# Routed expert rows scattered to their final slot inside the block loop, and read back as plain tiles

### What does this kernel compute?

```python
x_b = xn @ b_w.T + b_b                        # scanned over time to h_all
scan_out = h_all @ c_w.T + c_b
weights, indices = _gate(xn, gate_w)          # 4 of 16 experts for each token
c = zeros((T, 16)).at[arange(T)[:, None], indices].add(weights)
h1 = einsum('td,edi->tei', xn, w1)
h3 = einsum('td,edi->tei', xn, w3)
y = einsum('tei,eid,te->td', silu(h1) * h3, w2, c)
z = silu(xn @ ws1) * (xn @ ws3) @ ws2
out = x + scan_out + (y + z)
```

### Which lines change?

Each choice k of token t gets a fixed slot k*2048 + t in `yd`, which now has 4*2048 rows. The table that lists a token row for each place of the sorted list now carries that slot; `inv`, the token row, is the slot modulo 2048, and `sidx`, the target, is the slot, with padding places sent out of bounds so that they are not written. In the block loop GpSimd scatters `ye` with an indirect transfer in place of SyncE's plain store, and `ye` has four buffers. The end reads, on ScalarE's queue, one plain tile of 128 x 4 x 1024 elements (1 MB) for each token block in place of four gathers, up to nine ahead in place of six. The operations in the table's code change too. Its core:

```diff
     w2d = dram("w2d", [2048, 4096], BF16)
-    yd = dram("yd", [NB * 128, D], BF16)
+    yd = dram("yd", [4 * T, D], BF16)
...
         se = [sb(f"se{i}", 120 + i, 512) for i in range(2)]
-        ye = [sb(f"ye{i}", 122 + 2 * i, 1024) for i in range(3)]
+        ye = [sb(f"ye{i}", 122 + 2 * i if i < 3 else 195, 1024) for i in range(4)]
         cw = sb("cws", 160.5, 8192)
-        rw = [[sb(f"rw{i}_{j}", (128 + 8 * i if i < 3 else 8 + 8 * i) + 2 * j, 1024) for j in range(4)] for i in range(6)]
+        rw = [sb(f"rw{i}", (128, 136, 144, 32, 40, 48, 24, 152, 56)[i], 4096) for i in range(9)]
         bt = [sb(f"bt{i}", 179 + 4 * i if i < 4 else 199.25 if i == 4 else 76 + 4 * i if i < 11 else 4 * i - 44, 1024, F32)
...
                     e.wait_ge(bss[i].s, bss[i].at(8 + i))
-                for n in range(NB):
-                    b = n % LANES * LROWS + n // LANES
+                for n in (40, 44, 48, 52, 56):
+                    e.wait_ge(dv.s, dv.at("ye", n))
+                    bt_load((n - 40) // 4)
+                for n in range(NB - 4, NB - 1):
                     e.wait_ge(ac.s, ac.at("ye", n))
                     e.wait_ge(dv.s, dv.at("ye", n))
-                    yds[n % 3].up(e.dma_start(out=yd[b * 128:(b + 1) * 128, :], in_=ye[n % 3][:, :]), n)
-                    if n in (40, 44, 48, 52, 56):
-                        bt_load((n - 40) // 4)
-                    if NB - 4 <= n < NB - 1:
-                        for blk in range(4 * (n - NB) + 21, min(4 * (n - NB) + 25, 16)):
-                            bt_load(blk)
+                    for blk in range(4 * (n - NB) + 21, min(4 * (n - NB) + 25, 16)):
+                        bt_load(blk)
                 for blk in range(16):
...
                 last_row = e.to_reg(2047)
+                last_slot = e.to_reg(4 * T - 1)
...
+                def rows_out(n):
+
+                    b = n % LANES * LROWS + n // LANES
+                    e.wait_ge(ac.s, ac.at("ye", n))
+                    e.wait_ge(dv.s, dv.at("ye", n))
+                    yds[n % 4].up(e.indirect_dma_start(
+                        out=yd[:, :], out_offset=bass.IndirectOffsetOnAxis(ap=sidx[:, b:b + 1], axis=0),
+                        in_=ye[n % 4][:, :], in_offset=None, bounds_check=last_slot, oob_is_err=False), n)
+
                 e.wait_ge(cbl.s, cbl.at(0))
...
                         weights2(n + 3)
+                    if n:
+                        rows_out(n - 1)
                     if n in (8, 16, 24, 32):
...
                         cast_load(cwl, cw[:, j * 2048:(j + 1) * 2048], dI["cw"][:, j * 2048:(j + 1) * 2048], j)
-
-
-                e.wait_ge(pe.s, pe.at("y", NB - 1))
-                for i in range(3):
-                    e.wait_ge(yds[i].s, yds[i].at(max(n for n in range(NB) if n % 3 == i)))
-                for blk in range(16):
-                    if blk >= 6:
-                        e.wait_ge(pe.s, pe.at("out", blk - 6, 1))
-                    for k in range(4):
-                        rwl[blk % 6][k // 2].up(e.indirect_dma_start(
-                            out=rw[blk % 6][k][:, :], out_offset=None, in_=yd[:, :],
-                            in_offset=bass.IndirectOffsetOnAxis(ap=gidx[:, 4 * blk + k:4 * blk + k + 1], axis=0)), blk, k)
+                rows_out(NB - 1)
...
                     e.wait_ge(pe.s, pe.at("y", n))
-                    if n >= 3:
-                        e.wait_ge(yds[n % 3].s, yds[n % 3].at(n - 3))
-                    ac.up(e.activation(ye[n % 3][:, 0:512], PS[6][:, :], AF.Copy, scale=wrow[:, b:b + 1]), "ye", n)
+                    if n >= 4:
+                        e.wait_ge(yds[n % 4].s, yds[n % 4].at(n - 4))
+                    ac.up(e.activation(ye[n % 4][:, 0:512], PS[6][:, :], AF.Copy, scale=wrow[:, b:b + 1]), "ye", n)
...
                 y_out(NB - 1)
+
+                for n in range(NB - 4, NB):
+                    e.wait_ge(yds[n % 4].s, yds[n % 4].at(n))
+                slots = yd.rearrange("(k b p) d -> b p k d", k=4, p=128)
+                for blk in range(16):
+                    i = blk % 9
+                    if blk >= 9:
+                        e.wait_ge(pe.s, pe.at("out", blk - 9, 1))
+                    rwl[i].up(e.dma_start(out=rw[i][:, :].rearrange("p (k d) -> p k d", k=4), in_=slots[blk]), blk)
...
                     settle()
-                    dv.up(e.tensor_scalar(part(0), oq, vec[:, PIX:PIX + 1], None, OP.mult), "op", b)
-                    dv.up(e.tensor_scalar(part(1), oq, float(b), None, OP.mult), "oi", b)
+                    dv.up(e.tensor_scalar(part(0), oq, vec[:, PONE:PONE + 1], None, OP.mult), "op", b)
+                    dv.up(e.scalar_tensor_tensor(part(1), per(iot[:, 236:240], 80), float(b), oq, OP.add, OP.mult), "oi", b)
                     dv.up(e.tensor_tensor(part(2), oq, per(wkb[:, f], 80), OP.mult), "owh", b)
...
                     settle()
-                    dv.up(e.scalar_tensor_tensor(inv[:, :], rt[:, 592:672], 128.0, rt[:, 512:592], OP.mult, OP.add), "inv")
-                    dv.up(e.tensor_tensor(wrow[:, :], rt[:, 672:752], rt[:, 752:832], OP.add), "tables")
+                    slot, pad = rt[:, 832:912], rt[:, 912:992]
+                    dv.up(e.scalar_tensor_tensor(slot, rt[:, 592:672], 128.0, rt[:, 512:592], OP.mult, OP.add), "slot")
+                    dv.up(e.tensor_tensor(wrow[:, :], rt[:, 672:752], rt[:, 752:832], OP.add), "wrow")
+                    settle()
+                    dv.up(e.tensor_scalar(pad, slot, 0.0, vec[:, OOB:OOB + 1], OP.is_equal, OP.mult), "pad")
+                    dv.up(e.tensor_scalar(inv[:, :], slot, -1.0, 0.0, OP.add, OP.max), "row")
+                    settle()
+                    dv.up(e.scalar_tensor_tensor(sidx[:, :], slot, -1.0, pad, OP.add, OP.add), "sidx")
+                    dv.up(e.tensor_scalar(inv[:, :], inv[:, :], 2047, None, OP.bitwise_and), "tables")
...
                 def add_rows(blk):
-                    for k in (1, 3):
-                        e.wait_ge(rwl[blk % 6][k // 2].s, rwl[blk % 6][k // 2].at(blk, k))
+                    e.wait_ge(rwl[blk % 9].s, rwl[blk % 9].at(blk))
                     for h in range(2):
                         for k in range(4):
-                            inst = mm(PS[(2 * blk + h) % 8][:, :], identb[:, :], rw[blk % 6][k][:, h * 512:(h + 1) * 512],
+                            inst = mm(PS[(2 * blk + h) % 8][:, :], identb[:, :], rw[blk % 9][:, k * 1024 + h * 512:k * 1024 + (h + 1) * 512],
                                       False, k == 3)
```

More of the change, by code:

```diff
@@ L68, in _prep @@
         col(ins["L0_attn_D"]), col(ins["L1_attn_log_lambda"]), col(ins["L1_attn_b_b"]),
-        np.arange(128, dtype=f).reshape(128, 1), np.full((128, 1), 1e-5, f)], axis=1)
+        np.arange(128, dtype=f).reshape(128, 1), np.full((128, 1), 1e-5, f),
+        np.arange(1, 129, dtype=f).reshape(128, 1), 16384 + np.arange(128, dtype=f).reshape(128, 1)], axis=1)
     w["cb"] = ins["L1_attn_c_b"].reshape(1, 1024)
@@ L78, in _prep @@
     io[:, 232:236] = np.arange(4, 0, -1)
+    io[:, 236:240] = np.arange(4) * 16.0
     w["iota"] = io
@@ L150, in emit_program @@
         b2 = sb("b2s", 203.625, 1024)
-        vec = sb("vecs", 205.625, 28, F32)
+        vec = sb("vecs", 205.625, 30, F32)
         cst = sb("cst", 205.75, 48, F32)
@@ L247, in emit_program @@
         gidx = sb("gidx", 178.5, 64, I32)
+        sidx = sb("sidx", 178.5, 80, I32)
         RT = {"lg": 0, "sc": 256, "ms": 512, "t": 768, "oh": 1024, "wk": 2048, "m": 2112, "v": 2128, "g": 2144,
@@ L293, in emit_program @@
         xgl = sigs("xg_landed", 8)
-        yds = sigs("y_stored", 3)
+        yds = sigs("y_scattered", 4)
         cwl = sig("cw_landed", 16)
-        rwl = [sigs(f"rw{i}_landed", 2) for i in range(6)]
+        rwl = sigs("rows_landed", 9)
         btl = sigs("base_landed", 16)
         ots = sig("out_stored", 16)
-        BDT, ALG, DSK, LLM, BBI, PIX, EPS = 0, 1, 2, 10, 18, 26, 27
+        BDT, ALG, DSK, LLM, BBI, PIX, EPS, PONE, OOB = 0, 1, 2, 10, 18, 26, 27, 28, 29
         NRT, LAM, OML, OMB, TM1, TM8 = 0, 1, 9, 17, 25, 28
@@ L1416, in y_out @@
                     e.wait_ge(pe.s, pe.at("y", n))
-                    if n >= 3:
-                        e.wait_ge(yds[n % 3].s, yds[n % 3].at(n - 3))
-                    dv.up(e.tensor_scalar(ye[n % 3][:, 512:1024], PS[7][:, :], wrow[:, b:b + 1], None, OP.mult), "ye", n)
+                    if n >= 4:
+                        e.wait_ge(yds[n % 4].s, yds[n % 4].at(n - 4))
+                    dv.up(e.tensor_scalar(ye[n % 4][:, 512:1024], PS[7][:, :], wrow[:, b:b + 1], None, OP.mult), "ye", n)
                 xg_out(0)
```

### What did one profiled run look like?

How to read it: one execution, slowest core, us unless ns; L and a number is a source line. 1 busy time by engine, 2 the same in 40 slices (tenths; PEclk the granted TensorE clock), 3 DMA queues, 4 the chain that set the end, 5 groups by cost and what they waited for, 6 DMA issues and landing times.

```text
span 1954.7 us, 28772 instructions; the slowest of 8 cores (1925.1 to 1954.7 us)
## 1 busy us (share of the span) xinstructions
PE 1822.3 (93%) x9350; PEld 867.7 (44%) x9533; DVE 899.7 (46%) x1636; ACT 415.3 (21%) x637; POOL 521.7 (27%) x646
## 2 busy tenths in 40 slices
PE   5888999998999999999999999996999999999858
PEld 2444444443444444444444444442455555555423
DVE  4456555554522455555522496542344444444212
ACT  3443122222211122222210331100122222222100
POOL 1025021121100011111100212044555554553263
PEclk9999999999999999999999999998999999999979
DMA  9684376699968578878777999979866686683777
GB/s 208 132 212 161 101 122 108 94 137 128 121 169 169 116 123 123 126 118 125 104 170 151 156 116 147 113 224 312 285 200 198 185 284 213 145 281 95 251 213 234
DMA packets 121854, 325.87 MB, mean 167 GB/s; under 512 B 37808, under 2 KB 38192, under 8 KB 116464
## 3 DMA queue, kind: packets, MB, share of 16 engines
q0 software_dynamic: 76960, 216.45, 58.9%
q1 hardware_dynamic: 42448, 103.38, 15.9%
q10 hardware_dynamic: 2304, 4.20, 0.6%
HBM read 567.00 MB, written 112.98 MB: 348 GB/s over the span
## 4 chain that ended last, share of the span: by engine, by line
PE 84%; DMA 7%; DVE 3%; issue 2%; another core or an unknown queue 2%; ACT 1%; POOL 1%; SPq 0%; DVEq 0%; ACTq 0%; POOLq 0%
PE ps L1453 78%; DMA based<-xz 3%; PE ps L1457 3%; PE ps L1856 2%; DMA strm<-strm 2%; PE ps L1880 1%; DMA w13s<-w13d,widx 1%; DMA yd<-ye 0%; DMA xt<-x 0%; PE ps L1703 0%; ACT xn L653 0%; DMA xz<-x1d 0%; ACT xd L727 0%; DVE lnst L860 0%
## 5 line engine op out<-in xcount | busy, mean ns | idle before, releaser
L1453 PE MATMUL ps<-xta,strm 128*128 128x512 bf16 x2006 | 481.2, 380 | 10.3 <-DMA strm<-strm 6.9
L1453 PEld LDWEIGHTS ps<-xta,strm 128*128 128x128 bf16 x2048 | 200.4, 98 | 250.9 <-issue 11.5
L1453 PE MATMUL ps<-w13s,xgt 128*128 128x512 bf16 x1237 | 297.1, 383 | 6.4 <-DMA w13s<-w13d,widx 4.0
L1105 DVE TENSOR_TENSOR qt<-ps,wbc 128x512 bf16<-128x512 f32 x256 | 177.0, 692 | 203.1 <-PE ps L1457 158.4
L758 ACT ACTIVATE sil<-ps 128x512 bf16<-128x512 f32 x256 | 152.8, 597 | 459.5 <-PE ps L1457 243.8
L1453 PE MATMUL ps<-wds,act 128*128 128x512 bf16 x1001 | 225.6, 381 | 1.5 <-DVE act L1113 0.3
L488 POOL DMA_DIRECT2D strm<-strm x128 | 68.0, 538 | 561.9 <-PE ps L1453 520.2
L1453 PEld LDWEIGHTS ps<-w13s,xgt 128*128 128x128 bf16 x1264 | 117.8, 99 | 120.2 <-issue 9.7
L1453 PEld LDWEIGHTS ps<-wds,act 128*128 128x128 bf16 x1024 | 99.1, 98 | 116.9 <-issue 3.0
L1453 PE MATMUL ps<-w2s,aet 128*128 128x512 bf16 x606 | 147.9, 379 | 2.9 <-DVE aet L1438 1.6
L1110 DVE TENSOR_TENSOR mt<-qt,sil 128x512 bf16<-128x512 bf16 x256 | 109.0, 426 | 63.6 <-DVE qt L1105 32.9
(11 more groups left out here) (242 smaller groups left out, 1991.7 us busy)
## 6 DMA issues: line engine op xcount, KB each, us to landing
strm<-strm POOLq DMA_DIRECT2D x128, 304.0 KB, 6.8
w13d<-w POOLq DMA_DIRECT2D x64, 512.0 KB, 9.6
yd<-ye SPq DMA_DIRECT2D x79, 256.0 KB
w2d<-w POOLq DMA_DIRECT2D x32, 512.0 KB, 67.8
xt<-x SPq DMA_DIRECT2D x22, 512.0 KB, 16.0
xf<-xad SPq DMA_DIRECT2D x16, 512.0 KB, 4.6
wds<-wd POOLq DMA_DIRECT2D x32, 256.0 KB, 8.5
x1d<-xf SPq DMA_DIRECT2D x16, 512.0 KB, 5.3
```

The lines of the kernel that those rows point to most:

```text
L1105: dv.up(e.tensor_tensor(qt[s][:, :], PS[2 + b][:, :], wbc[s][:, t], OP.mult), f"q{s + 1}", u, g)
L1453: return e.matmul(dst, lhsT, rhs, start=start, stop=stop)
```

### How fast was the old version?

| | us |
|---|---|
| median of 3 executions | 1961.49 |
| all executions | 1960.57, 1961.49, 2234.81 |
| span of the profiled execution, slowest core | 1954.7 |
| spans of its cores | 1925.1 to 1954.7 |

### Faster or slower?

Run time went up by 2.1%.

The changed kernel is slower: the ratio to the kernel before is 1.0207, 95% interval 1.0165 to 1.0249, some 40 us on 1962.06 us. (Its executions were 1998.85, 2011.52, 2254.19 and 2388.12 us; in the last two the cores of one die ran at a lower clock, so the ratio rests on the first two.) The profiled execution took 1998.85 us, with a span of 1997.3 us.

A forecast was written before the change was run, and what follows sets the result against it. TensorE was taken to bound the blocks, at no added cost, and transfers the end: 25.2 MB in 93 us from 1841 us, ending near 1934 us. With the last store, 18 to 20 us saved: 1942 us, 8 in 10 between 1922 and 1964.

The forecast's parts named there:

- Four take 5.2 of the 5.85 us, so it fits. I expect no cost there.: Expert blocks: GpSimd's three indirect transfers of about 1 us become four, with about 0.3 us between two; no cost expected.
- The scatter is queued behind weights needed no later than the row buffer.: Expert blocks: a block's scatter queues behind a later block's weights, needed no later than the freed row buffer; no cost.
- The strongest way to the other side: Expert blocks: late weights cost 0.6 us in each of 79, 47 us, less 19 at the end: 1990 us; slower by over 2%: 0.07.
- The stop of 22.49 us: Middle of the end, 32 gathers outstanding: most of the 32 us between 103 and 71 us of matmuls; not all comes back.
- 18 to 20 us saved: The end, from 1829.5 to 1951.7 us: transfers end near 1934 us, after TensorE's 1919 us; with the last store, 1942 us.
- the 270 GB/s that I assumed: The end: rate that larger plain reads might reach, so that 25.2 MB from 1841 us take 93 us.
- The 227 GB/s from which I started: The end before the change: average rate at which rows and outputs ran in this stretch.
- the 25.2 MB of my sum: The end: transfers that stay, 16.8 MB of rows in and 8.4 MB of output.

### Why was the prediction wrong?

I predicted 1942 us, a gain of about 1%; the kernel became 2.1% slower (1.0165 to 1.0249). The main cause of that is the fourth indirect transfer that GpSimd issues in each expert block. On the four cores of one die it makes TensorE's completion signals late (on the slowest core by up to 3.8 us in the middle of the loop), so that VectorE and ScalarE start late and TensorE then waits for them. The blocks there take 521 to 562 us in place of 479 to 486 us; on the other die they take 476 to 479 us. With the scatter replaced by a plain store in block order (which leaves out the placing by token) and the new end kept, the kernel took 1926.43 us, 0.983 of the time before.

- **"Four take 5.2 of the 5.85 us, so it fits. I expect no cost there."** This is the step that failed. The prediction took the fourth transfer to be free, because four issues fit in GpSimd's time. They did fit: on core 0 TensorE stayed busy for 400 of 400 us with four indirect transfers a block. But that judged the transfer only by GpSimd's own time, and TensorE's signals were late. With the scatter kept and the row gather made plain the time was 1925.25 us and no core lost; with a plain store for the scatter and an extra 64 KB gather on GpSimd it was 2001.56 us, with a third of the signals late on one die. A full GpSimd is not the cause: with the scatter kept, the row gather made plain and a 0.96 us memset in its place on GpSimd, the time was 1924.82 us.
- **The scatter is queued behind weights needed no later than the row buffer.** It held: the weights were waited for 4.3 us in all of the slowest core's blocks, and no freed row buffer shows among TensorE's waits.
- **The strongest way to the other side: a late GpSimd, late weights, 47 us in the blocks.** The prediction gave this little weight. The place and the culprit were right and the size was a little over half of the worst core's 82.8 us, but the mechanism was not: the wait was for VectorE, which had not been told that TensorE was done.
- **The stop of 22.49 us is TensorE waiting while 32 gathers are outstanding.** I tied it to the gathers being outstanding. On that core the products had ended 16 us before VectorE started; it was the same lateness of signals, and the slower die's own. The spans by core of the kernel before stood at 1952.6 us on one die and 1926.1 us on the other, in the middle; the prediction asked why the end was slow, and not why on one die only. The four cores without it had an end of 97 to 101 us, not 120 to 128 us, with the same gathers issued at the same pace. That was the evidence, ahead of the result, that dense indirect transfers cost one die something that another gets free.
- **"18 to 20 us saved" at the end, as transfers bind before TensorE does.** The term was mis-sized and its limit was wrong: the end fell by 34.3 us on the slowest cores, and to 87 to 89 us on all, and TensorE sets it, with 5.34 us for 24 matmuls to the last. The transfers moved at 302 GB/s, not the 270 GB/s that I assumed. The 227 GB/s from which I started is an average over a stretch with the stop in it, and it counts all 28.54 MB and not only the 25.2 MB of my sum: on core 5 of the kernel before, where the signals were on time, the same gathers ran at 299 GB/s. From the last product to the first matmul on the rows it took 15.2 us, 3.4 us less than before: 7.08 us for the last scatter and 6.24 us for the first tile.

Of the 34 us, about 10 are the end itself (97 to 101 us before on the die whose signals were on time, 87 to 89 us after). The rest is put down to the held signals and to the lower clock after them: on core 2 the granted clock was 0.74 from 1880 to 1900 us, and the first 24 matmuls after the stop took 7.62 us, not 5.34 us. The change took the held signals out of the end and put them into the blocks, where there are 79 chances for them.

Two things stay open. Why only one die shows it: it was cores 0 to 3 in the kernel before and in the kernel with a plain store and an extra gather, cores 4 to 7 in the changed kernel. And what holds the signals. In all eight traces (before, after and six trial kernels) the die with late signals is the one on which the trace also lacks records of TensorE's semaphore updates (34 to 59 of 1558 in cores 4 to 7 of the changed kernel, 0 to 10 in the others), so the recording of the trace may take part in it. Missing records alone bring no loss: with the scatter kept and the row gather made plain, 84 to 102 of 1558 were missing on cores 0 to 3 and at most 3% of the signals there were late. The core spans of every execution here are on record, so none is known to have run without the recording, and nothing separates the two further. Nor is it settled whether the count in 5.85 us matters or the pause between indirect transfers: with a plain transfer as the fourth there was a pause of 1.28 us and no loss.

The Trainium skill, page "TensorE: Matmul & The Clock Gate", section "The cost: per-tile semaphore tail", says that completion increments of matmuls serialise and prices each at about 26 ns. Here three came 0.09 us apart once they were released, over three times that price, and the first of them came 3.8 us after its matmul; where the two differ, the measurement stands.

### What carries over to other kernels?

Before adding an indirect transfer to a loop, count those that GpSimd issues in one turn, and look whether on any core in the kernel's trace a consumer starts long after TensorE's matmul has ended; compare the dies there, since the slower one sets the time. An indirect transfer that takes work out of an exposed end isn't hidden in a loop that already issues three in 5.85 us. A plain store on another queue cost nothing, and with it the new end gained 1.7%, but in a kernel that leaves out the placing by token; a kernel that keeps it and gains was not found here. Merging two weight gathers frees an issue but also joins their waits: it cost 30 to 46 us in the blocks here, and the time was that of the kernel before (1962.63 us).

### What did the runs show of the hardware?

- TensorE's completion signals can be held while its matmuls go on: mostly 1 to 4 us in the block loop, and up to 26 us (core 3) in the old end, where GpSimd issued 32 gathers mostly 1.25 us apart. They then arrive together. ScalarE's and VectorE's signals were not held on core 7 between 1400 and 1800 us: those on record came within 0.02 us of their instruction.
- It struck the cores of one die alone, with the same program on the other at full pace: 2068 against 2463 matmuls in 400 us on cores 7 and 0 of the changed kernel.
- Four indirect transfers in 5.85 us brought it on, whether the fourth was a scatter of 256 KB or a gather of 64 KB; three did so for at most 6% of the signals, also beside a plain transfer or a memset on GpSimd.
- An indirect transfer occupies GpSimd for 1.0 us in the profile, and on core 7 the last scatter landed 7.08 us after its issue. The Trainium skill, page "Perfetto Trace Analysis", section "DMA Instruction — SWDGE (GPSIMD)", says that the profiled end of such an instruction is the end of descriptor writing and not of the data's movement; the two numbers agree with that.
